# Gated cross-attention and ternary feed-forward block: new instruction orders, and the first and last tiles moved in row halves over two queues

## The chip, the cores and the metric

One core of a Trainium2 chip runs the kernel. The metric is the device time of one execution in microseconds (us), median of several runs. A second number, the span, is the time from the first to the last instruction of one profiled execution. Engines are named as in the profile: PE is TensorE, DVE is VectorE, ACT is ScalarE, POOL is GpSimd, SP is the sync engine, which here only issues DMAs.

## The reference

x is 4 x 256 x 256, the context 4 x 256 x 256, all float32. Cut to what matters:

```python
x = x + tanh(g_xattn) * einsum(quant_act_1x128(layernorm(x)), quant_weight_128x128(ctx))
n = layernorm(x)
h = silu(bit_linear(n, w_gate)) * bit_linear(n, w_up)        # 256 -> 1024
h = ln_weight * h * rsqrt(mean(h * h) + 1e-6)
x = x + tanh(g_ffn) * bit_linear(h, w_down)                   # 1024 -> 256
```

The first product quantises its operands to 8-bit floats, per row and 128 columns for the activations and per 128 x 128 block for the context. bit_linear quantises each row of its input to 8-bit integers by the row's largest absolute value, and each weight matrix to -1, 0, 1 by its mean absolute value.

## The kernel before

The 1024 rows of x are eight tiles of 128 rows, t = 0 to 7; batch b holds tiles 2b and 2b+1. Everything is resident in SBUF. Each engine has one program, written out by hand as a list of calls of small helpers; a helper waits on semaphores, issues one operation or a few, and raises a semaphore. The order of the calls is the order of execution on that engine, so a call that waits holds up all that stands behind it.

- **Loads** (SP, from line 309): x tile 0, x of batch 1 (`load_x`, line 310), the context's first half, the two gates, x of batches 2 and 3, the context's second half, then the three weights and ln_weight. ScalarE issues x tile 1 (line 574).
- **Cross-attention, in two halves i = 0, 1 of four tiles.** VectorE takes statistics (`x_stats` 774, `x_aggr` 778). `centre_x` (ScalarE 583, GpSimd 382, VectorE 782) subtracts the mean; `x_amaxes`, `x_max`, `x_invert` (788 to 802) with GpSimd's `root_1` (376, 378) give the scales, `scale_x` (389) applies them, and `small_x`, `low_x` on VectorE (813, 818) and `halve_x` on ScalarE (595) split the result into three fp8 parts, which TensorE adds and transposes (`turn_x`, 1148). The context goes the same way: `ctx_amax`, `turn_ctx_max` (1134), `ctx_column_max`, `ctx_diagonal`, `spread_ctx_max` (1138), `ctx_clip`, `ctx_invert`, GpSimd's `scale_ctx` (398), then `halve_ctx`, `small_ctx`, `low_ctx` (807, 824, 829), `turn_ctx`, `move_ctx`. `attn` (1184) multiplies; `add_attn` on VectorE (894, 900) scales by `attn_gain` (420, from `ctx_gain` 407 and `x_gains` 413) and adds x. For tiles 6 and 7 ScalarE's `part_attn` (638) and GpSimd's `add_x` (441) take a part.
- **Weights.** `abs_sum` on ScalarE (608), `weight_sum` on TensorE (1144), `weight_scale` and `weight_invert` (866, 871), `round_weights`, `ternary` (VectorE 877, GpSimd 508), `turn_weights` (1201), `move_weights` (ScalarE 627, VectorE 882). `weight_unit` (427) keeps a small scale.
- **Second norm and quantisation.** `x1_stats`, `x1_aggr` (906, 910), `centre_x1` (ScalarE 643, GpSimd 452, VectorE 914), `row_amax2`, GpSimd's `root_2` (446, 448), `row_max2` (927), `row_invert2`, `row_scales`, `quant_2`, `turn_q2`, `move_q2`.
- **Feed-forward, tile by tile.** TensorE `gate` and `up` (1227); ScalarE `gate` (667) makes the silu; VectorE `gated` (948) makes h; `square_sum` (ScalarE 675) and `root_3` (484) the norm; `weigh_h` (GpSimd 479, VectorE 956), `h_amax` (960), `row_max3` (966), `row_invert3`, `quant_3`, `turn_q3` (1256), `move_q3` (ScalarE 691), `down` (1278), then `residual` on VectorE (985), or `scale_down` (697) with GpSimd's `add_x1` (502) for tiles 1 and 2.
- **Stores** (SP, line 343 on): batches 0 to 2 in one DMA each, the last two tiles in one each, each when its y is done.

## Time and profile before

| | us |
|---|---|
| median of 3 runs (lowest, highest) | 75.17 (74.64, 75.23) |
| the profiled execution, its own time | 74.58 |
| its span | 72.8 |

The engines' busy shares of the span are PE 67%, PEld 46%, DVE 85%, ACT 76%, POOL 81%. The profile is read as follows: a time is a start from the span's beginning, a duration that of one operation as the hardware recorded it; the remark in brackets is how long the engine had sat idle before and what ended that; PE is the matmul and PEld its weight load. Neighbouring operations of one line are merged into one row, with their count behind an x.

### The profile page before, as it was taken

How to read it: one execution, taken by the hardware profiler on the slowest of the kernel's cores; microseconds unless marked ns; L12 is line 12 of the kernel's file. 1: busy time of each engine (PE TensorE's matmuls, PEld its weight loads, DVE VectorE, ACT ScalarE, POOL GpSimd, SP SyncE). 2: the span in 40 equal slices, each digit the busy share in tenths (PEclk: the TensorE clock that was granted, in tenths of full speed). 3: DMA queues.
4: the chain of work that ended last, by engine and by line, in shares of the span. 5: the costliest groups of instructions: out<-in, count | busy, mean ns of one | idle time of the engine just before them, and what ended most of it. 6: DMA issues, size and time to landing. Idle time of an engine off the chain costs nothing.

```text
span 72.8 us, 1386 instructions
## 1 busy us (share of the span) xinstructions
PE 49.1 (67%) x400; PEld 33.7 (46%) x400; DVE 62.0 (85%) x155; ACT 55.3 (76%) x84; POOL 58.7 (81%) x89
## 2 busy tenths in 40 slices
PE   0000248999899555546883896939999996959940
PEld 0000028879786464422230542616564744848920
DVE  0197999889789998989999999899999998997440
ACT  3370075998899999694799999999999999973300
POOL 6816838739899998989999998999999989559900
DMA  0889999999200000000000000000000000000185
GB/s 9 285 253 292 336 365 364 347 401 414 104 0 5 9 0 0 5 0 0 0 0 0 5 0 0 0 0 9 0 0 0 0 0 5 0 0 9 62 334 180
DMA packets 5003, 6.90 MB, mean 95 GB/s; under 512 B 260, under 2 KB 3844, under 8 KB 4996
## 3 DMA queue, kind: packets, MB, share of 16 engines
q1 hardware_dynamic: 4852, 6.69, 27.0%
q10 hardware_dynamic: 144, 0.13, 0.5%
q8 instruction: 3, 0.05, 0.3%
q14 instruction: 4, 0.03, 0.1%
HBM read 5.77 MB, written 1.05 MB: 94 GB/s over the span
## 4 chain that ended last, share of the span: by engine, by line
POOL 29%; PE 17%; issue 15%; DVE 15%; DMA 12%; SPq 4%; ACT 4%; POOLq 0%; DVEq 0%
DMA wg_sb<-in_L_ffn_w_gate_dram 12%; POOL hw L479 5%; DVE amax L960 5%; DVE h L948 4%; PE ps_u L1227 4%; PE ps_d L1278 4%; POOL m L448 3%; ACT w_junk L608 3%; POOL c_v L398 3%; POOL x_v L389 3%; PE ps_x L1278 2%; PE ps_g L1227 2%; POOL x1c L452 2%; PE ps_spare L1256 2%; POOL w_tern L508 2%
## 5 line engine op out<-in xcount | busy, mean ns | idle before, releaser
L479 POOL TENSOR_TENSOR hw<-h,lnw 128x1024 f32<-128x1024 f32 x6 | 14.2, 2364 | 0.3 <-DVE m L966 0.2
L948 DVE SCALAR_TENSOR_TENSOR h<-ps_u,row_scale,silu 128x1024 f32<-128x1024 f32 x8 | 10.2, 1278 | 0.4 <-issue 0.4
L667 ACT ACTIVATE silu<-ps_g,row_scale 128x1024 f32<-128x1024 f32 x8 | 8.9, 1111 | 1.1 <-PE ps_g L1227 1.1
L1227 PE MATMUL ps_u<-wuT,q2T 128*128 128x512 f16 x32 | 8.2, 377 | 2.3 <-DVE h L948 2.1
L960 DVE TENSOR_REDUCE amax<-hw 128x1 f32<-128x1024 f32 x8 | 9.7, 1207 | 0.0
L1227 PE MATMUL ps_g<-wgT,q2T 128*128 128x512 f16 x32 | 8.2, 379 | 1.4 <-ACT silu L667 1.4
L675 ACT ACTIVATE h_sq<-h 128x1025 f16<-128x1025 f32 x8 | 8.5, 1066 | 0.1
L1134 PE MATMUL ps_x<-ident_f,c_pmax 128*32 128x128 f32 x4 | 1.2, 414 | 8.7 <-DVE c_pmax L836 8.7
L1278 PE MATMUL ps_d<-wdT,q3T 128*128 128x256 f16 x48 | 6.2, 272 | 1.0 <-DVE y L985 0.7
L691 ACT ACTIVATE q3T<-ps_spare 128x512 f32<-128x512 f32 x8 | 4.9, 608 | 2.4 <-PE ps_spare L1256 2.4
L774 DVE BATCH_NORM_STATS2 bn<-x_sb 128x6 f32<-128x256 f32 x8 | 3.1, 409 | 3.3 <-DMA x_sb<-in_x_dram 3.3
L398 POOL TENSOR_TENSOR c_v<-ctx_sb,c_inv 128x1024 f32<-128x1024 f32 x2 | 4.1, 2046 | 1.5 <-DVE c_inv L854 1.5
L1256 PE MATMUL ps_spare<-ident,q 128*128 128x128 f16 x64 | 4.9, 219 | 0.6 <-POOL q L497 0.6
L1227 PEld LDWEIGHTS ps_u<-wuT,q2T 128*128 128x128 f16 x32 | 2.6, 96 | 5.9 <-issue 3.9
L1278 PEld LDWEIGHTS ps_d<-wdT,q3T 128*128 128x128 f16 x48 | 4.4, 97 | 2.1 <-issue 1.3
L1227 PEld LDWEIGHTS ps_g<-wgT,q2T 128*128 128x128 f16 x32 | 2.7, 97 | 5.0 <-issue 2.7
L1256 PEld LDWEIGHTS ps_spare<-ident,q 128*128 128x128 f16 x64 | 4.0, 98 | 1.9 <-POOL q L497 1.1
L1201 PE MATMUL ps_spare<-ident,w_tern 128*128 128x128 f16 x48 | 4.2, 250 | 0.8 <-ACT wgT L627 0.8
L389 POOL TENSOR_TENSOR x_v<-xc,x_inv 128x1024 f32<-128x1024 f32 x2 | 3.8, 1900 | 1.1 <-DVE x_inv L802 1.0
L497 POOL TENSOR_SCALAR q<-hw,inv 128x1024 f32<-128x1024 f32 x3 | 3.4, 1117 | 1.6 <-DVE inv L972 1.6
L683 ACT ACTIVATE q<-hw,inv 128x1024 f32<-128x1024 f32 x4 | 4.6, 1154 | 0.0
L1201 PEld LDWEIGHTS ps_spare<-ident,w_tern 128*128 128x128 f16 x48 | 3.8, 114 | 1.8 <-DVE w_tern L877 1.2
(129 smaller groups left out, 156.6 us busy)
## 6 DMA issues: line engine op xcount, KB each, us to landing
ctx_sb<-in_ctx_dram SPq DMA_DIRECT2D x2, 512.0 KB, 5.5
wg_sb<-in_L_ffn_w_gate_dram SPq DMA_DIRECT2D x1, 1024.0 KB, 8.4
wu_sb<-in_L_ffn_w_up_dram SPq DMA_DIRECT2D x1, 1024.0 KB, 10.9
wd_sb<-in_L_ffn_w_down_dram SPq DMA_DIRECT2D x1, 1024.0 KB, 11.7
x_sb<-in_x_dram SPq DMA_DIRECT2D x3, 256.0 KB, 4.6
out_dram<-y SPq DMA_DIRECT2D x3, 256.0 KB, 2.0
lnw<-in_L_ffn_ln_weight_dram SPq DMA_DIRECT2D x1, 512.0 KB, 9.8
out_dram<-y SPq DMA_DIRECT2D x2, 128.0 KB, 2.1
```

Source lines behind the costliest of these rows:

```text
L389: pool.tensor_tensor(x_v8[:, ts, :].rearrange("p t (k d) -> p t k d", k=K), xc[:, ts, :].rearrange("p t (k d) -> p t k d", k=K), x_inv[:, ...
L398: pool.tensor_tensor(c_v8[:, cs, :].rearrange("p r (k d) -> p r k d", k=K), ctx_sb[:, cs, :].rearrange("p r (k d) -> p r k d", k=K), c_inv ...
L479: pool.tensor_tensor(hw[:, t % HW_BUFS, :], h[:, t % 3, 0:F], lnw[:, :], ALU.mult).then_inc(s_hw[t], 1)
L667: act.activation(silu[:, t % 2, :], ps_g[:, :], ACT.Silu, scale=row_scale[:, t, GATE:GATE + 1]).then_inc(s_silu, 1)
L675: act.activation(h_sq[:, :], h[:, t % 3, :], ACT.Square, scale=Q_UNIT * F**-0.5, accum_out=sumsq[:, t:t + 1]).then_inc(s_sumsq, 1)
L691: act.activation(q3T[:, t % 2].rearrange("p c m -> p (c m)").bitcast(F32), spare[t % 2], ACT.Copy).then_inc(s_q3T[t], 1)
L948: dve.scalar_tensor_tensor(h[:, t % 3, 0:F], ps_u[:, :], row_scale[:, t, UP:UP + 1], silu[:, t % 2, :], ALU.mult, ALU.mult).then_inc(s_h, 1)
L960: dve.tensor_reduce(amax3[:, t:t + 1], hw[:, t % HW_BUFS, :], AX.X, ALU.max, apply_absolute_value=True).then_inc(s_amax3, 1)
L1201: last = pe.transpose(ps_wT[n][:, c * P:(c + 1) * P], src, ident[:, :])
L1227: last = pe.matmul(ps[:, c * BANK:(c + 1) * BANK], q2T[:, (t // J) % 2, t % J, k, :], wT[:, k, c * BANK:(c + 1) * BANK], start=(k == 0), s ...
L1256: last = pe.transpose(ps_q3T[t % 2][:, c * P:(c + 1) * P], low_half(q3[:, t % 2, c * P:(c + 1) * P]), ident[:, :])
L1278: pe.matmul(ps_down[t], q3T[:, t % 2, c, :], wdT[:, c, :], start=(c == 0), stop=False)
```

## The change

The x tiles 0 and 1 are each loaded as two DMAs of 64 rows: rows 0 to 63 from SP, rows 64 to 127 from ScalarE; each tile's semaphore now counts both halves. The last tile of the output leaves in the same two halves. The order of calls is new on GpSimd, ScalarE, VectorE and TensorE; most calls stay on their engine. Four change engines: centre_x(0) goes from ScalarE to GpSimd, centre_x1(0) from GpSimd to ScalarE, centre_x1(1) from ScalarE to GpSimd, and move_q3(7) from ScalarE to VectorE, which gets a helper for it. The diff, with "..." between its parts:

```diff
...
                 sp.dma_start(x_sb[:, b * J:(b + 1) * J, :], x_v[:, b]).then_inc(d_x[b], 16)
 
             def load_x_tile(j):
-                sp.dma_start(x_sb[:, j, :], x_v[:, 0, j]).then_inc(d_x[0], 16)
+                sp.dma_start(x_sb[0:P // 2, j, :], x_v[0:P // 2, 0, j]).then_inc((d_x[0], d_x_second)[j], 16)
 
             def load_ctx(i):
                 sp.dma_start(ctx_sb[:, i * HB * K:(i + 1) * HB * K, :].rearrange("p (b n) d -> p b n d", n=K),
...
                 sp.dma_start(gates_row[:, 1:2], g_ffn.unsqueeze(0)).then_inc(d_gates, 16)
 
             load_x_tile(0)
+            load_x_tile(1)
             load_x(1)
             load_ctx(0)
             load_gates()
...
                 for t in range(J * b, J * (b + 1)):
                     wait_y(sp, t)
                 sp.dma_start(out_v[:, b], y[:, J * b:J * (b + 1), :]).then_inc(s_out, 16)
-            for j in range(J):
-                wait_y(sp, T - J + j)
-                sp.dma_start(out_v[:, B - 1, j], y[:, T - J + j, :]).then_inc(s_out, 16)
-            sp.wait_ge(s_out, 16 * (B - 1 + J))
+            wait_y(sp, T - 2)
+            sp.dma_start(out_v[:, B - 1, 0], y[:, T - 2, :]).then_inc(s_out, 16)
+            wait_y(sp, T - 1)
+            sp.dma_start(out_v[0:P // 2, B - 1, 1], y[0:P // 2, T - 1, :]).then_inc(s_out, 16)
+            sp.wait_ge(s_out, 16 * (B + 2))
 
         @block.gpsimd
         def _(pool):
...
                 pool.tensor_scalar(w_tern[:, w % 2, :], w_int[:, w % 2, :], 1.0, -1.0, ALU.min,
                                    ALU.max).then_inc(s_wtern[w], 1)
 
+            centre_x(0)
             root_1(0)
+            x_gains(0)
             scale_x(0)
-            x_gains(0)
             scale_ctx(0)
-            ctx_gain(0)
             centre_x(7)
             root_1(1)
-            weight_unit(GATE)
+            ctx_gain(0)
             attn_gain(0)
             scale_x(1)
             scale_ctx(1)
             attn_gain(1)
-            centre_x1(0)
+            weight_unit(GATE)
+            weight_unit(UP)
             ctx_gain(1)
             x_gains(1)
-            weight_unit(UP)
+            weight_unit(DOWN)
             attn_gain(2)
-            weight_unit(DOWN)
+            attn_gain(3)
+            centre_x1(1)
             root_2(0)
-            attn_gain(3)
             round_weights(DOWN)
             row_scales(0)
             root_2(1)
             ternary(DOWN)
+            quant_2(1)
             row_scales(1)
-            quant_2(1)
             add_x(6)
             root_2(2)
             add_x(7)
...
             root_3(0)
             row_scales(2)
             weigh_h(1)
+            centre_x1(7)
             root_2(3)
-            centre_x1(7)
             root_3(1)
             weigh_h(2)
+            root_3(2)
             weigh_h(3)
+            down_gains(0)
             row_scales(3)
-            down_gains(0)
-            root_3(2)
-            down_gains(1)
             root_3(3)
             quant_3(1)
             root_3(4)
+            down_gains(1)
             weigh_h(5)
             down_gains(2)
             root_3(5)
...
 
         @block.scalar
         def _(act):
-            act.dma_start(x_sb[:, 1, :], x_v[:, 0, 1]).then_inc(d_x_second, 16)
+
+            for j in range(J):
+                act.dma_start(x_sb[P // 2:P, j, :], x_v[P // 2:P, 0, j]).then_inc((d_x[0], d_x_second)[j], 16)
             act.preload_act_table(ACT.Silu)
 
             def gates_tanh():
...
                 act.wait_ge(s_dgain, t + 1)
                 act.activation(y[:, t, :], ps_down[t], ACT.Copy, scale=down_gain[:, t:t + 1]).then_inc(s_ya, 1)
 
-            centre_x(0)
             centre_x(1)
             centre_x(2)
             ctx_diagonal(0)
             halve_x(0)
+            gates_tanh()
             centre_x(4)
-            gates_tanh()
             centre_x(5)
+            centre_x(6)
             abs_sum(GATE)
             move_x(0)
-            centre_x(6)
+            ctx_diagonal(1)
             abs_sum(UP)
-            ctx_diagonal(1)
             move_ctx(0)
-            abs_sum(DOWN)
             round_weights(UP)
             move_weights(0)
+            abs_sum(DOWN)
             halve_ctx(1)
             halve_x(1)
-            centre_x1(1)
             move_weights(2)
+            centre_x1(0)
             move_weights(3)
             move_ctx(1)
             quant_2(0)
...
             gate(0)
             part_attn(6)
             centre_x1(4)
+            centre_x1(5)
             part_attn(7)
-            centre_x1(5)
             move_q2(1)
             square_sum(0)
             gate(1)
             quant_2(2)
+            move_weights(4)
+            gate(2)
             centre_x1(6)
-            gate(2)
-            move_weights(4)
             square_sum(1)
             gate(3)
             quant_3(0)
...
             square_sum(3)
             quant_2(3)
             move_down_sums()
+            gate(5)
             move_q3(0)
-            gate(5)
             square_sum(4)
             quant_3(2)
             gate(6)
             square_sum(5)
             move_q3(1)
+            move_q3(2)
             gate(7)
+            scale_down(1)
             quant_3(3)
-            move_q3(2)
-            scale_down(1)
             square_sum(6)
+            scale_down(2)
             move_q3(3)
-            scale_down(2)
             quant_3(5)
             move_q3(4)
             square_sum(7)
             move_q3(5)
             move_q3(6)
-            move_q3(7)
+
+            wait_y(act, T - 1)
+            act.dma_start(out_v[P // 2:P, B - 1, 1], y[P // 2:P, T - 1, :]).then_inc(s_out, 16)
 
         @block.vector
         def _(dve):
             def x_stats(t):
                 if t % J == 0:
-                    dve.wait_ge(d_x[t // J], 16)
+                    dve.wait_ge(d_x[t // J], 32 if t == 0 else 16)
                 elif t == 1:
-                    dve.wait_ge(d_x_second, 16)
+                    dve.wait_ge(d_x_second, 32)
                 dve.bn_stats(bn[:, t, :], x_sb[:, t, :]).then_inc(s_bn, 1)
 
             def x_aggr(t):
...
                 dve.tensor_scalar(q3[:, t % 2, :], hw[:, t % HW_BUFS, :], inv3[:, t, 0:1], MAGIC, ALU.mult,
                                   ALU.add).then_inc(s_q3[t], 1)
 
+            def move_q3(t):
+                dve.wait_ge(s_q3p, t + 1)
+                if t >= 2:
+                    dve.wait_ge(s_dmm, t - 1)
+                dve.tensor_copy(q3T[:, t % 2].rearrange("p c m -> p (c m)").bitcast(F32),
+                                spare[t % 2]).then_inc(s_q3T[t], 1)
+
             def residual(t):
                 dve.wait_ge(s_dmm, t + 1)
                 dve.wait_ge(s_dgain, t + 1)
...
             ctx_amax(0)
             x_stats(4)
             x_stats(5)
+            ctx_column_max(0)
             x_aggr(4)
-            ctx_column_max(0)
             small_x(0)
-            x_aggr(5)
             x_stats(6)
             ctx_clip(0)
-            x_aggr(6)
+            x_aggr(5)
             ctx_invert(0)
             low_x(0)
+            x_stats(7)
+            x_aggr(6)
             ctx_amax(1)
-            x_stats(7)
             halve_ctx(0)
             small_ctx(0)
+            x_aggr(7)
             low_ctx(0)
+            ctx_column_max(1)
+            x_amaxes(1)
             weight_scale(GATE)
-            x_aggr(7)
             weight_invert(GATE)
-            ctx_column_max(1)
+            x_max(1)
             round_weights(GATE)
-            x_amaxes(1)
-            ternary(GATE)
             weight_scale(UP)
-            x_max(1)
             weight_invert(UP)
             x_invert(1)
+            ternary(GATE)
+            add_attn(0)
             ctx_clip(1)
-            add_attn(0)
+            x1_stats(0)
             ctx_invert(1)
+            ternary(UP)
             add_attn(1)
-            x1_stats(0)
+            x1_aggr(0)
             move_weights(1)
-            x1_aggr(0)
-            weight_scale(DOWN)
-            ternary(UP)
             x1_stats(1)
             small_ctx(1)
+            weight_scale(DOWN)
+            x1_aggr(1)
             weight_invert(DOWN)
-            x1_aggr(1)
             low_ctx(1)
             small_x(1)
             low_x(1)
+            add_attn(2)
             row_amax2(0)
-            add_attn(2)
+            x1_stats(2)
             row_max2(0)
-            x1_stats(2)
+            x1_aggr(2)
             row_invert2(0)
-            x1_aggr(2)
             add_attn(3)
             x1_stats(3)
             x1_aggr(3)
...
             gated(0)
             add_attn(6)
             row_amax2(2)
+            add_attn(7)
+            row_max2(2)
             x1_stats(6)
-            row_max2(2)
-            add_attn(7)
             row_invert2(2)
+            x1_stats(7)
             x1_aggr(6)
-            x1_stats(7)
             gated(1)
             h_amax(0)
             x1_aggr(7)
+            move_q2(2)
+            row_max3(0)
             gated(2)
-            row_max3(0)
-            move_q2(2)
             row_invert3(0)
             h_amax(1)
             row_amax2(3)
+            gated(3)
             row_max3(1)
             row_max2(3)
-            gated(3)
+            move_weights(5)
+            row_invert2(3)
+            h_amax(2)
             row_invert3(1)
-            row_invert2(3)
-            move_weights(5)
-            h_amax(2)
             gated(4)
-            h_amax(3)
             row_max3(2)
             move_q2(3)
+            h_amax(3)
             row_invert3(2)
+            row_max3(3)
             gated(5)
-            row_max3(3)
+            row_invert3(3)
             weigh_h(4)
-            row_invert3(3)
             residual(0)
             h_amax(4)
             gated(6)
...
             quant_3(7)
             residual(4)
             residual(5)
+            move_q3(7)
             residual(6)
             residual(7)
 
...
             spread_ctx_max(0)
             spread_gates()
             turn_x(0)
+            turn_ctx_max(1)
             weight_sum(GATE)
-            turn_ctx_max(1)
             turn_ctx(0)
             weight_sum(UP)
             spread_ctx_max(1)
             attn(0)
+            turn_weights(0)
             attn(1)
-            turn_weights(0)
+            attn(2)
             turn_weights(1)
+            turn_weights(2)
+            attn(3)
             weight_sum(DOWN)
-            attn(2)
-            attn(3)
-            turn_weights(2)
             turn_weights(3)
             turn_ctx(1)
             turn_x(1)
...
             attn(5)
             attn(6)
             up(0)
+            turn_q2(1)
             attn(7)
-            turn_q2(1)
             gate(1)
             up(1)
+            turn_weights(4)
             gate(2)
-            turn_weights(4)
+            turn_q2(2)
             up(2)
-            turn_q2(2)
+            turn_weights(5)
             gate(3)
             up(3)
             gate(4)
-            turn_weights(5)
             turn_q3(0)
             up(4)
             sum_down()
             gate(5)
             turn_q2(3)
             up(5)
+            gate(6)
             down(0)
-            gate(6)
             turn_q3(1)
+            turn_q3(2)
             up(6)
             gate(7)
-            turn_q3(2)
             down(1)
             up(7)
+            down(2)
             turn_q3(3)
-            down(2)
             turn_q3(4)
             down(3)
             turn_q3(5)
```

## Rows read from the trace of the kernel before

**Rows 1.** The page: busy us (share of the span) xinstructions of each engine

```profile
PE 49.1 (67%) x400; PEld 33.7 (46%) x400; DVE 62.0 (85%) x155; ACT 55.3 (76%) x84; POOL 58.7 (81%) x89
```

**Rows 2.** Chain that ended last, in order of time: start, us, what (GpSimd's stretch)

```profile
19.20 0.19 POOL w_unit L427
...
45.55 0.49 POOL x1c L452
```

**Rows 3.** Busy us (xinstructions) in 36 to 64.4 us: PE, PEld, DVE, ACT, POOL, clock, DMA

```profile
36.00:64.40 28.40, 23.56 (x178) 13.64 (x178) 27.50 (x54) 28.10 (x46) 25.89 (x31) 1.00 0.00 1
```

**Rows 4.** Timeline of VectorE (start, us, engine, line, what, idle before): first three bn_stats

```profile
3.31 0.75 DVE L774 BATCH_NORM_STATS2 bn<-x_sb 128x6 f32<-128x256 f32 x2 [3.31 <-DMA x_sb<-in_x_dram]
...
4.07 0.41 DVE L774 BATCH_NORM_STATS2 bn<-x_sb 128x6 f32<-128x256 f32 x1
```

**Rows 5.** Line 310, three loads of x pairs: ns min/median/max of issue; to landing

```profile
L310 SPq DMA_DIRECT2D x_sb<-in_x_dram x3: 356/421/432, 1.2 to 3.2; - x3
...
DMA to landing us min/median/max: 2.9/4.6/4.9
```

**Rows 6.** Timeline of GpSimd: scale_x(0) and x_gains(0)

```profile
7.63 1.90 POOL L389 TENSOR_TENSOR x_v<-xc,x_inv 128x1024 f32<-128x1024 f32 x1 [0.99 <-DVE x_inv L802]
...
9.49 0.21 POOL L413 TENSOR_TENSOR x_gain<-x_m,x_inv 128x8 f32<-128x8 f32 x1
```

**Rows 7.** Timeline, first half of the context: low_ctx(0), turn_ctx_max(1), turn_ctx(0)

```profile
14.62 0.68 DVE L829 TENSOR_SCALAR c_parts<-c_parts 128x1024 fp8e4<-128x1024 fp8e4 x1
...
15.19 0.63 PE L1134 MATMUL ps_x<-ident_f,c_pmax 128*32 128x128 f32 x2
...
15.76 2.74 PE L1148 MATMUL ps_u<-ident,c_parts 128*128 128x128 f16 x24
```

**Rows 8.** Timeline: VectorE and GpSimd steps that meet, and their like alone

```profile
10.94 0.67 DVE L818 TENSOR_SCALAR x_parts<-x_parts 128x1024 fp8e4<-128x1024 fp8e4 x1
...
11.17 2.19 POOL L398 TENSOR_TENSOR c_v<-ctx_sb,c_inv 128x1024 f32<-128x1024 f32 x1 [1.48 <-DVE c_inv L854]
...
21.70 1.90 POOL L398 TENSOR_TENSOR c_v<-ctx_sb,c_inv 128x1024 f32<-128x1024 f32 x1
...
23.52 0.69 DVE L877 TENSOR_SCALAR w_tern<-w_int 128x2048 f16<-128x2048 int16 x1
23.56 0.71 POOL L420 TENSOR_TENSOR gain<-c_gain,x_gain 128x8 f32<-128x8 f32 x1
...
29.06 0.20 POOL L420 TENSOR_TENSOR gain<-c_gain,x_gain 128x8 f32<-128x8 f32 x1
```

**Rows 9.** Timeline: small GpSimd steps, and VectorE's row_max2(0)

```profile
27.30 0.19 POOL L427 TENSOR_SCALAR w_unit<-w_mean 128x1 f32<-128x1 f32 x1
...
27.57 0.20 POOL L420 TENSOR_TENSOR gain<-c_gain,x_gain 128x8 f32<-128x8 f32 x1
...
29.12 0.34 DVE L927 TENSOR_SCALAR m<-amax,m 128x1 f32<-128x1 f32 x2 [0.35 <-POOL m L448]
```

**Rows 10.** Timeline: ScalarE and VectorE ahead of the packed stretch

```profile
35.97 0.51 ACT L643 ACTIVATE x1c<-x,mv 128x256 f32<-128x256 f32 x1 [0.42 <-DVE mv L910]
...
36.35 0.18 DVE L910 BATCH_NORM_AGGREGATE mv<-bn 128x2 f32<-128x6 f32 x1
...
36.41 0.63 ACT L638 ACTIVATE x<-ps_spare,gain 128x128 f32<-128x128 f32 x2
...
37.80 1.07 ACT L675 ACTIVATE h_sq<-h 128x1025 f16<-128x1025 f32 x1
```

**Rows 11.** Timeline: silu(2) on ScalarE, gated(2) on VectorE

```profile
41.27 1.09 ACT L667 ACTIVATE silu<-ps_g,row_scale 128x1024 f32<-128x1024 f32 x1
...
42.85 1.29 DVE L948 SCALAR_TENSOR_TENSOR h<-ps_u,row_scale,silu 128x1024 f32<-128x1024 f32 x1
```

**Rows 12.** DMA queues in 70.4 to 72 us: packets, MB, share of 16 engines

```profile
q1 hardware_dynamic: 456, 0.55, 97.4%
```

**Rows 13.** Timeline of VectorE: first products of add_attn(0)

```profile
20.32 0.61 DVE L894 SCALAR_TENSOR_TENSOR x<-ps_u,gain,x_sb 128x128 f32<-128x128 f32 x2 [0.73 <-PE ps_u L1184]
```

## The prediction

> **What bounds the kernel now.** I read four views in this order: the busy times on the page, the chain of work that ended last in order of time, the timeline round each place that the diff touches, and busy time by stretch. Over the whole span VectorE is busy 85%, GpSimd 81%, ScalarE 76% [rows 1], so no engine is the bound by its average. The chain tells more: from 19.20 to 45.55 us it stays almost wholly on GpSimd [rows 2], piece after piece of its written order. What stands in that queue and in which place is therefore time, between those two points. After that VectorE and ScalarE are both packed: from 36.0 to 64.4 us ScalarE works 28.10 of 28.40 us and VectorE 27.50 [rows 3]. A lateness that either takes into this stretch is carried to its end, as there is nothing idle to take it back. So I work out how late GpSimd comes to its first root_2, and from that how late VectorE and ScalarE enter the packed stretch.
>
> **The change part by part.**
>
> *Loads.* Before, the first bn_stats starts at 3.31, when tile 0 lands, the third at 4.07 [rows 4]; the third needs x(1), issued at 1.15, whose landing took 2.9 us, the least of the three [rows 5], that is 4.05. The halves can bring tile 0 sooner, as half the bytes stand ahead of its last row on each queue. But the third bn_stats has no slack against x(1), and x(1) is now one issue further back on SP, 0.42 us by the like issues [rows 5]. The bytes ahead of it are the same, so I take it to land as before. Value 0; from -0.37 (one bn_stats, half of 0.75, earlier) to +0.42 (all of the shift). All later loads stand 0.42 later in SP's queue too; the gate weights are met by a ScalarE that comes later itself, as it now runs tanh and three centres first.
>
> *x_gains(0) ahead of scale_x(0).* Before, scale_x(0) starts at 7.63 and x_gains(0) follows at 9.49 with 0.21 us [rows 6]. Put first, it and its dispatch push scale_x(0), the scale of the context and the context parts back by up to 0.25. What hides it: the context parts end at 15.30 (14.62 + 0.68), but TensorE turns them only at 15.76, since turn_ctx_max(1) starts at 15.19 and stands between [rows 7]. The new order puts turn_ctx_max(1) ahead of weight_sum(GATE), so it runs earlier and that 0.46 is freed; the 0.25 eats half, and weight_sum(GATE), which now stands there behind a later sum of absolute values, the rest. Both together 0; from -0.46 to +0.25. So x_invert(1) ends where it did, at about 19.6. centre_x(0) on GpSimd fills idle time there and takes a ScalarE turn that waits for statistics anyway: 0.
>
> *Ternary steps on VectorE.* ternary(GATE) now follows x_invert(1) directly, which also releases scale_x(1) on GpSimd; ternary(UP) follows ctx_invert(1), which releases scale_ctx(1). Rows show what such a meeting costs: scale_ctx(0), started at 11.17 inside a VectorE fp8 step (10.94 to 11.61), took 2.19 us, scale_ctx(1) took 1.90, so 0.29 more for 0.44 of overlap; attn_gain(1), 0.04 after ternary(UP) began, took 0.71 where attn_gain(3) took 0.20 [rows 8]. The new order pays 0.29 twice and saves the 0.51: +0.07. From -0.51 (no meeting) to +0.87 (both ternaries in full, 2 x 0.69, less 0.51).
>
> The Trainium skill speaks to this. SBUF — State Buffer, section "Who interferes with whom", says that a VectorE instruction in a two-port mode and a GpSimd instruction exclude each other for a whole instruction, whichever was issued first. The stretch of 0.29 for 0.44 here is less than that; by the rule in full the result is the second rival below.
>
> *Small steps on GpSimd ahead of root_2(0).* weight_unit(GATE) stood before scale_x(1) and now stands behind scale_ctx(1); attn_gain(3) stood behind root_2(0) and now ahead. A small step with dispatch costs 0.27 (w_unit 27.30 to gain 27.57) [rows 9]; attn_gain(3) likewise 0.28. Together 0.55; from 0 (they slip in between the locks) to 0.55. One centring in this place is swapped for another: 0 in length, but centre_x1(1) now stands at the end of it, directly ahead of the root. VectorE reached row_max2(0) at 29.12 and had waited 0.35 for the root [rows 9]. The root thus comes 0.07 + 0.55 = 0.62 later; VectorE meanwhile does x1_stats(2) (0.33), which was behind it, so VectorE itself loses only 0.3.
>
> *What ScalarE makes of it.* quant_2(0) starts 0.6 to 0.8 late. Before, ScalarE had idle 0.42 ahead of centre_x1(4) (35.97), then ran part_attn(7) at 36.41 and centre_x1(5) after it, whose statistics (36.35 + 0.18) were there by then [rows 10]. Now centre_x1(5) stands ahead of part_attn(7) and meets its statistics, which come 0.3 later (36.8), so the idle time that should take up the delay is spent waiting: centre_x1(5) (0.51) ends near 37.35, part_attn(7) (0.63) near 38.0, move_q2(1) after both near 38.5, and the first square_sum, at 37.80 before, starts some 0.6 late. VectorE's own 0.3 grows where it waits for ScalarE's silu. I take what enters the packed stretch as the larger of the two, **+0.6**. From 0 (idle time takes it up) to +0.9 (quant_2(0)'s 0.8 and a wait behind it).
>
> *Later moves.* move_weights(4) goes ahead of gate(2) and a centring goes behind it, so silu(2), which ended at 42.36 (41.27 + 1.09), ends later by the difference: one ScalarE step of 1024 columns less one of 256, some 0.5 (1.09 less the 0.51 of a centring) [rows 10, 11]; gated(2) began at 42.85 [rows 11], slack 0.49, and row_max3(0) and move_q2(2) now go ahead of it. 0; up to +0.5. The swaps round down(0), move_q3(2), scale_down(1), quant_3(3) and down_gains(1) move work inside queues that consume it over 0.5 us later: 0, within 0.3 either way.
>
> *End.* move_q3(7) goes to VectorE, between residual(5) and residual(6), where it waited for TensorE: 0. The last tile leaves in two halves, but between 70.4 and 72.0 the one queue keeps the 16 engines 97.4% full [rows 12]; the bytes are the same. A saved piece of issue, -0.05; from -0.2 to +0.1.
>
> **Sum.** 0 + 0 + 0.6 - 0.05, about +0.6 us. The profiled execution took 74.58 (span 72.8 and 1.8 round it): 75.2. It lies 0.6 under the median of the three runs, 75.17, and 0.06 under their lowest. Against the median the same sum gives 75.8; for a run that may lie anywhere between I say **75.7**.
>
> **Rivals.**
>
> *The filled hole stays filled (faster).* VectorE had sat 0.73 us before add_attn(0) at 20.32 [rows 13]. ternary(GATE) now runs in that hole. If GpSimd's small steps slip between VectorE's long ones, so that root_2(0) comes before VectorE asks for it, what counts is the hole (-0.7) and the 0.46 on TensorE in part: -0.9, 74.3 against the median. For it: 0.73 is wide idle time on a packed engine. Against: TensorE's weight_sum(UP) must come first, and GpSimd is the chain there. It decides if row_max2(0) starts before 28.4 (29.12 less the hole).
>
> *The lock in full.* Each ternary stops GpSimd for all that they overlap (0.5 each, not 0.29) and VectorE's ternary(UP) stands behind a scale_x(1) still running (0.3): +0.4 and +0.3 on top of the 0.6, so +1.3, 76.5. For it: the 0.71 for a 0.20 step. Against: 0.29 for 0.44.
>
> *Nothing moves.* The new lateness falls into ScalarE's idle time before 36 and the two orders end alike: 0, within 0.4, 75.2. For it: the same instructions on nearly the same engines, the same drain. Against: the chain on GpSimd.
>
> **How the numbers follow.** Forecast 0.35, faster rival 0.30, lock 0.20, nothing moves 0.15. The measurement tells about 1%, 0.75 us. The forecast, +0.6 with 0.4 either way, gives 0.13 slower and 0.22 same; the lock 0.18 and 0.02; nothing moves 0.13 same, 0.01 slower, 0.01 faster; the faster rival 0.21 faster and 0.09 same. Faster 0.22, same 0.46, slower 0.32. The start and the locks have bounds below zero (-0.37, -0.51) that no case holds; for them I move 0.06 from same to faster: 0.28, 0.40, 0.32. The range takes in the faster rival's middle and the lock's: 74.2 to 76.7; the forecast alone 75.3 to 76.1.
>
> **What would show it.** Right: scale_x(1) and scale_ctx(1) over 2.1 us; row_max2(0) starting 0.4 to 0.9 later than 29.12; ScalarE's first square_sum 0.4 to 0.9 later than 37.80 and its work without holes from there on; the third bn_stats at 4.0 to 4.5; the time from the last residual to the end as before. Wrong: row_max2(0) no later than 29.2, a shorter stretch from 36 to the last residual, or x_invert(1) off 19.6 by over 0.4.

## The result and the profile after

The changed kernel takes 75.32 us (median of 8 runs, 75.25 to 75.7), the kernel before 74.67 (8 runs, 74.32 to 75.23): ratio 1.0079 [1.0049, 1.0109]. The slowdown, 0.65 us, is about the forecast's +0.6, and 75.32 is 0.4 under the 75.7 given. But that the sum came out is luck, as errors cancel in it: the start and the end lost far more than I had put down, the middle won what I had not seen. The profiled executions, 75.57 against 74.58 with spans of 73.8 and 72.8, show where. They lie 0.99 apart where the medians lie 0.65 apart, so the stretches below add up to some 0.3 too much.

Start of a step in both, us, and what each stretch between two of them adds:

| step | before | after | added in the stretch |
|---|---|---|---|
| x_invert(0), VectorE | 7.23 | 8.42 | +1.19 |
| x_invert(1), VectorE | 19.34 | 20.08 | -0.45 |
| row_max2(0), VectorE | 29.12 | 30.27 | +0.41 |
| square_sum(0), ScalarE | 37.80 | 38.82 | -0.13 |
| gated(7), VectorE | 60.34 | 60.94 | -0.42 |
| residual(7), VectorE | 70.00 | 70.60 | 0.00 |
| end of the span | 72.8 | 73.8 | +0.40 |

The page of after, busy time and the granted clock in 40 slices:

```profile
PE 49.9 (68%) x400; PEld 33.7 (46%) x400; DVE 63.1 (86%) x156; ACT 54.2 (73%) x82; POOL 58.5 (79%) x90
...
PEclk9999999999995556999999999999999999999998
```

Against [rows 1], VectorE and GpSimd have one instruction more and ScalarE two fewer: work moved, none was saved.

The timeline of after, DMA issues and the first bn_stats (start, us, engine, line, what, idle before):

```profile
0.71 1.47 SPq L313 DMA_DIRECT2D x_sb<-in_x_dram  x2
0.72 1.20 ACTq L579 DMA_DIRECT2D x_sb<-in_x_dram  x2
...
2.23 0.61 SPq L310 DMA_DIRECT2D x_sb<-in_x_dram  x1
...
3.17 0.43 DVE L780 BATCH_NORM_STATS2 bn<-x_sb 128x6 f32<-128x256 f32 x1 [3.17 <-DMA x_sb<-in_x_dram]
...
3.86 0.43 DVE L780 BATCH_NORM_STATS2 bn<-x_sb 128x6 f32<-128x256 f32 x1 [0.27 <-DMA x_sb<-in_x_dram]
...
5.23 0.43 DVE L780 BATCH_NORM_STATS2 bn<-x_sb 128x6 f32<-128x256 f32 x1 [0.86 <-DMA x_sb<-in_x_dram]
```

The first bn_stats is 0.14 sooner than the 3.31 of before [rows 4], the second now waits for its own halves, and the third is 1.16 later, at 5.23 against 4.07. Its x(1) is issued at 2.23 instead of 1.15, because the two halves ahead of it hold SP's queue for 1.47 us; from issue to landing it takes 3.0 where it took 2.9 [rows 5]. The ten profiles of kernels with the loads of before, before among them, have the third bn_stats at 4.06 to 4.32 and x_invert(0) at 7.23 to 7.50; before is early among them, so of the 1.19 at x_invert(0) at least 0.92 is the change.

The timeline of after, VectorE and GpSimd round the ternary steps and ahead of the root:

```profile
20.08 0.21 DVE L808 RECIPROCAL x_inv<-x_m 128x12 f32<-128x12 f32 x1
20.20 0.63 DVE L883 TENSOR_SCALAR w_tern<-w_int 128x2048 f16<-128x2048 int16 x1
20.46 2.13 POOL L391 TENSOR_TENSOR x_v<-xc,x_inv 128x1024 f32<-128x1024 f32 x1 [1.64 <-DVE x_inv L808]
20.75 0.60 DVE L900 SCALAR_TENSOR_TENSOR x<-ps_u,gain,x_sb 128x128 f32<-128x128 f32 x2
...
22.35 0.79 DVE L883 TENSOR_SCALAR w_tern<-w_int 128x2048 f16<-128x2048 int16 x1
22.58 2.31 POOL L400 TENSOR_TENSOR c_v<-ctx_sb,c_inv 128x1024 f32<-128x1024 f32 x1
...
28.23 0.35 POOL L422 TENSOR_TENSOR gain<-c_gain,x_gain 128x8 f32<-128x8 f32 x2
28.68 0.48 POOL L454 TENSOR_SCALAR x1c<-x,mv 128x256 f32<-128x256 f32 x1
...
30.27 0.34 DVE L933 TENSOR_SCALAR m<-amax,m 128x1 f32<-128x1 f32 x2
```

add_attn(0) (20.75) no longer waits: the 0.73 ahead of it [rows 13] is filled by ternary(GATE). Both scalings are stretched where they meet a ternary step, 2.13 and 2.31 us against 1.90 [rows 8], and the attention gain pair stands ahead of the centring and the root.

The timeline of after, VectorE in the packed stretch, and below it the same place before:

```profile
43.78 0.39 DVE L945 TENSOR_SCALAR q2T<-ps_x 128x512 f16<-128x512 f16 x1
...
44.09 0.20 DVE L972 TENSOR_SCALAR m<-amax,m 128x1 f32<-128x1 f32 x1
44.21 1.27 DVE L954 SCALAR_TENSOR_TENSOR h<-ps_u,row_scale,silu 128x1024 f32<-128x1024 f32 x1
...
46.59 0.67 DVE L926 TENSOR_REDUCE amax<-x1c 128x2 f32<-128x512 f32 x1
47.19 1.27 DVE L954 SCALAR_TENSOR_TENSOR h<-ps_u,row_scale,silu 128x1024 f32<-128x1024 f32 x1
```

```profile
46.13 0.69 DVE L920 TENSOR_REDUCE amax<-x1c 128x2 f32<-128x512 f32 x1 [0.35 <-POOL x1c L452]
46.73 0.20 DVE L966 TENSOR_SCALAR m<-amax,m 128x1 f32<-128x1 f32 x1
46.92 0.34 DVE L927 TENSOR_SCALAR m<-amax,m 128x1 f32<-128x1 f32 x2
47.19 1.28 DVE L948 SCALAR_TENSOR_TENSOR h<-ps_u,row_scale,silu 128x1024 f32<-128x1024 f32 x1
```

gated(2) starts 1.36 later than before [rows 11] and gated(3) at the same 47.19. Between them VectorE no longer waits 0.35 for the centred tile 7, and four small steps that stood between the two now stand ahead of the one (43.78, 44.09) or behind the other.

The timeline of after at the end; then the DMA engines' busy tenths in 71.1 to 73.8 us (40 slices of 0.07 us), and ScalarE's half of the last tile (KB, us from issue to landing):

```profile
70.60 0.48 DVE L998 SCALAR_TENSOR_TENSOR y<-ps_x,down_gain,x 128x256 f32<-128x256 f32 x1 [0.50 <-PE ps_x L1293]
71.11 0.52 SPq L351 DMA_DIRECT2D out_dram<-y  x1
71.12 0.55 ACTq L771 DMA_DIRECT2D out_dram<-y  x1
```

```profile
DMA  9979999698999994145899899851000000000000
...
out_dram<-y ACTq DMA_DIRECT2D x1, 64.0 KB, 2.3
```

From the end of residual(7) to the end of the span it takes 2.72 us, 2.32 before (70.48 to 72.8). The DMA engines fall to one tenth busy near 72.2, before the halves come through; in before the queue kept them 97.4% full up to 72.0 [rows 12].

Ratios below are to the kernel before, run beside each kernel on the same chip, with their 95% intervals. Of oneq only four executions were timed and the profiled one was disturbed, so of its profile only the durations of the issues are used.

### The profile page after: what moved, and what is told of

It is laid out like the page before. It is cut to its first block, busy times and chain, and to the rows that moved or that the text cites. A ratio compares the mean times of both kernels' runs of the same rounds, so it can differ in the third digit from the quotient of the medians.

```text
span 73.8 us, 1389 instructions
## 1 busy us (share of the span) xinstructions
PE 49.9 (68%) x400; PEld 33.7 (46%) x400; DVE 63.1 (86%) x156; ACT 54.2 (73%) x82; POOL 58.5 (79%) x90
## 4 chain that ended last, share of the span: by engine, by line
DVE 45%; PE 16%; issue 15%; POOL 12%; DMA 4%; SPq 2%; ACT 1%; DVEq 1%; POOLq 0%
DVE h L954 7%; DVE amax L966 6%; DVE x L906 4%; DMA x_sb<-in_x_dram 4%; PE ps_u L1241 4%; PE ps_d L1292 4%; DVE x_amax L794 3%; POOL c_v L400 3%; DVE x L900 3%; PE ps_spare L1270 3%; PE ps_x L1292 2%; DVE bn L912 2%; POOL m L450 2%; SPq L313 2%; DVE w_tern L883 2%
## 5 line engine op out<-in xcount | busy, mean ns | idle before, releaser
L481 POOL TENSOR_TENSOR hw<-h,lnw 128x1024 f32<-128x1024 f32 x6 | 13.4, 2238 | 0.0
L1215 PE MATMUL ps_spare<-ident,w_tern 128*128 128x128 f16 x48 | 4.8, 265 | 1.0 <-DVE x L906 0.8
L696 ACT ACTIVATE q3T<-ps_spare 128x512 f32<-128x512 f32 x7 | 4.1, 603 | 1.5 <-PE ps_spare L1270 1.5
L491 POOL TENSOR_SCALAR down_gain<-m,inv,w_unit 128x1 f32<-128x1 f32 x8 | 4.7, 586 | 0.0
```

Source lines behind the costliest of these rows:

```text
L481: pool.tensor_tensor(hw[:, t % HW_BUFS, :], h[:, t % 3, 0:F], lnw[:, :], ALU.mult).then_inc(s_hw[t], 1)
L491: pool.tensor_scalar(down_gain[:, t:t + 1], m3[:, t, 0:1], inv3[:, t, 1:2], w_unit[:, DOWN:DOWN + 1], ALU.mult, ALU.mult).then_inc(s_dgain, 1)
L1215: last = pe.transpose(ps_wT[n][:, c * P:(c + 1) * P], src, ident[:, :])
```

## The experiments

**The change taken apart.** *orders* is after with the loads and stores of before; *loads* and *stores* are before with that edit alone; *loadsback* is after with the loads of before. The edits of loads and stores, in words:

```diff
# loads (the diff's lines 313, 333, 577 to 579, on before)
+load_x_tile(0), load_x_tile(1): rows 0 to 63 on SP; rows 64 to 127 on ScalarE's queue
# stores (lines 348 to 352, 770 to 772, on before)
+out_v[0:P // 2, B - 1, 1] on SP; out_v[P // 2:P, B - 1, 1] on ScalarE's queue
```

> The changed kernel with loads and stores as before: the new orders alone. Theory A (the two DMA edits cost, the orders gain): about 0.993 to 0.985 of the kernel before, some 74.1 us or less; third bn_stats at about 4.1, row_max2(0) before 29.3 us. Theory B (the prediction's: orders cost 0.6 us, DMA edits nothing): 1.008, 75.3 us; row_max2(0) at 29.5 to 30.0.

> The kernel before with the x tiles 0 and 1 in row halves over two queues, nothing else. Theory A: slower by 0.7 to 1.2 us, 1.009 to 1.016, third bn_stats near 5.2 us. Theory B: no change, 0.998 to 1.003, third bn_stats near 4.1 to 4.5.

> The kernel before with the last output tile in row halves over two queues, nothing else. Theory A: the end of the last residual to the end of the span grows from 2.3 to 2.7 us, 1.004 to 1.006. Theory B: -0.2 to +0.1 us, 0.997 to 1.001.

> The changed kernel with only the loads as before (stores still in halves). Theory A: 0.4 us over the orders alone, so about 0.990 to 0.998. Theory B: 1.008, as the changed kernel.

| kernel | median us | ratio | what its profile shows |
|---|---|---|---|
| orders | 74.24 | 0.9956 [0.9926, 0.9985] | row_max2(0) 29.25, square_sum(0) 37.81, gated(3) 46.20, residual(7) 69.67 |
| loads | 75.04 | 1.0069 [1.0039, 1.0098] | third bn_stats 4.96, x_invert(0) 8.15 |
| stores | 75.19 | 1.0067 [1.0031, 1.0104] | 2.73 from the last residual to the end |
| loadsback | 74.54 | 1.0001 [0.9969, 1.0032] | 2.65 from the last residual to the end |

So the orders win 0.4% and each of the two DMA edits loses 0.7%: -0.44 + 0.69 + 0.67 = +0.92%, measured together 0.79%, which the intervals allow. Theory A has the sign right for all three edits, but not the sizes: all four ratios lie outside what it gave, those of orders and loads nearer to 1, those of stores and loadsback above. One profiled execution can mislead here: that of stores has residual(7) at 70.49, 0.49 later than before, though its edit lies behind it. ScalarE's absolute sum of the gate weights starts at 13.12 in it and at 12.62 in before, as their load landed 8.9 us after its issue and not 8.4. So I read the end alone from it, +0.41.

The timeline of loads, issues and the first bn_stats:

```profile
0.71 1.46 ACTq L577 DMA_DIRECT2D x_sb<-in_x_dram  x2
0.72 1.18 SPq L313 DMA_DIRECT2D x_sb<-in_x_dram  x2
1.95 0.58 SPq L310 DMA_DIRECT2D x_sb<-in_x_dram  x1
...
4.96 0.43 DVE L777 BATCH_NORM_STATS2 bn<-x_sb 128x6 f32<-128x256 f32 x1 [0.17 <-DMA x_sb<-in_x_dram]
```

The late x(1) is there without the new orders: it is the load edit's own. Of the 0.92 by which x_invert(0) is late here (8.15), 0.60 is left at x_invert(1) (19.94).

**What makes the halves dear: two queues, or 64 rows?** *cols* issues the same 64 KB pieces on the same queues, as 128 rows of half the columns; *oneq* issues the four 64-row halves on SP alone; *stcols* does the last output tile as *cols* does the loads. All three on before; the cuts leave out the semaphores.

```diff
# cols
+sp.dma_start(x_sb[:, j, 0:P], x_v[:, 0, j, 0:P])
+act.dma_start(x_sb[:, j, P:D], x_v[:, 0, j, P:D])
# oneq
+for rows in (slice(0, P // 2), slice(P // 2, P)):
+    sp.dma_start(x_sb[rows, j, :], x_v[rows, 0, j])
# stcols
+sp.dma_start(out_v[:, B - 1, 1, 0:P], y[:, T - 1, 0:P])
+act.dma_start(out_v[:, B - 1, 1, P:D], y[:, T - 1, P:D])
```

> The kernel before with x tiles 0 and 1 each as two column halves (128 rows of 512 bytes) over the two queues: as many DMAs and bytes as in row halves. If the 64-row form is what is slow to issue: each issue about 0.4 us, the third bn_stats at 4.2 to 4.6, at most 0.3 us slower than before (1.000 to 1.004). If two queues that issue at once hold each other up, or the number of DMAs does it: issues of 0.55 to 0.85, third bn_stats near 5, 1.007.

> The kernel before with the four row halves of x tiles 0 and 1 all on SP, ScalarE issuing none. If the 64-row form is slow in itself: 0.55 us or more per issue, x(1) issued after 2.9 us. If two queues at once do it: about 0.4 us per issue, x(1) issued near 2.4 us. Slower than before in either case, 1.005 to 1.015.

> The kernel before with the last output tile in two column halves (128 rows of 512 bytes) over the two queues. If the 64-row form is what costs at the end too: issues of about 0.4 us, landing 1.9 to 2.1, no change from before (0.997 to 1.003). If ScalarE's queue as such lands late: its half lands 2.2 to 2.4 after issue, 1.004 to 1.007 as with row halves.

Measured: cols 74.64, 1.0029 [0.9987, 1.0071]; oneq 76.51, 1.0257 [1.0189, 1.0325]; stcols 74.62, 1.003 [0.9996, 1.0063]. The groups by line (ns min/median/max of an issue), of after on SP, cols on SP, oneq on SP, and stcols on both queues:

```profile
L313 SPq DMA_DIRECT2D x_sb<-in_x_dram x2: 577/710/842, 0.7 to 1.3; - x2
```

```profile
L313 SPq DMA_DIRECT2D x_sb<-in_x_dram x2: 383/400/416, 0.7 to 1.2; - x2
```

```profile
L314 SPq DMA_DIRECT2D x_sb<-in_x_dram x4: 549/582/596, 0.7 to 2.6; - x4
```

```profile
L350 SPq DMA_DIRECT2D out_dram<-y x1: 332/332/332, 70.5 to 70.5; - x1
...
L769 ACTq DMA_DIRECT2D out_dram<-y x1: 374/374/374, 70.5 to 70.5; - x1
```

With 128 rows a piece of 64 KB is issued in 0.33 to 0.46 us, whichever queue. With 64 rows it takes 0.55 to 0.60 where only one queue works and 0.52 to 0.86 where two do. So the shape alone makes the halves dear. The two longest, 0.84 (after, SP) and 0.86 (loads, ScalarE), occur only where both queues issue row halves at once; what makes them longer still is not shown. The x(1) that follows two 64-row halves on SP takes 0.58 to 0.61 to issue, behind column halves 0.42. In cols the third bn_stats is at 4.45, so up to 0.38 of the delay is the extra issue in SP's queue, and the other 0.5 of loads (4.96) goes with the row halves. In stcols the end takes 2.40 us from the last residual: of the 2.73 in stores, 0.33 is the shape. Neither cols nor stcols is shown to differ from before. The time of oneq lies above the 1.005 to 1.015 expected of it; how its late loads come to cost that much is not shown.

**The middle: which order gives what.** Four edits of *orders*, each taking one thing back, on VectorE (*tern*), GpSimd (*x1c7*, *pool_small*) and TensorE (*pe_swap*). *pe_swap_again* is the kernel of pe_swap in a second profiled execution.

```diff
# tern: VectorE
 round_weights(GATE)
+ternary(GATE)
 weight_scale(UP), weight_invert(UP), x_invert(1)
-ternary(GATE)
# x1c7: GpSimd
 weigh_h(1)
-centre_x1(7)
 root_2(3)
+centre_x1(7)
# pool_small: GpSimd
 attn_gain(0)
+weight_unit(GATE)
 scale_x(1), scale_ctx(1), attn_gain(1)
-weight_unit(GATE)
...
-attn_gain(3)
 centre_x1(1), root_2(0)
+attn_gain(3)
# pe_swap: TensorE
-turn_ctx_max(1)
 weight_sum(GATE)
+turn_ctx_max(1)
```

> The new orders alone, with VectorE's ternary(GATE) ahead of weight_scale(UP) and x_invert(1) again. If it was what stood ahead of x_invert(1): that step 0.4 to 0.65 us later than in the orders alone (11.67 after x_invert(0) there), scale_x(1) back at 1.90 us instead of 2.12, so GpSimd 0.2 to 0.4 late at row_max2(0), time 0 to 0.4 us over the orders alone (0.995 to 1.001). If not: x_invert(1) unchanged, time as the orders alone or 0.2 us under.

> The new orders alone, with GpSimd's centre_x1(7) behind root_2(3) again. If its place is what takes VectorE's idle time before row_amax2(3) (0.35 us before) away: that wait is back and gated(3) starts 0.3 to 0.9 us later, time 0.2 to 0.5 us over the orders alone (0.998 to 1.002). If not: as the orders alone, 0.993 to 0.998.

> The new orders alone, with GpSimd's weight_unit(GATE) ahead of scale_x(1) and attn_gain(3) behind root_2(0), as before. If the prediction's term of 0.55 us is real and carried to the end: row_max2(0) 0.3 to 0.55 us earlier and the time 0.3 to 0.5 us under the orders alone, 0.989 to 0.992 of before. If it is hidden later: 0.993 to 0.997.

> The new orders alone, with weight_sum(GATE) ahead of turn_ctx_max(1) on TensorE again. If this swap is what brings x_invert(1) forward (19.06 against 19.34 us): turn_ctx(0) starts later or its products stay long, x_invert(1) at 19.4 to 19.8, 0.2 to 0.5 us over the orders alone (0.998 to 1.002 of before). If not: as the orders alone, 0.993 to 0.998.

> The kernel of pe_swap once more, for a second profile: its 12 times fell into two groups, 74.02 to 74.44 (5) and 74.65 to 75.11 (7), and the first profile, 74.02 with a span of 72.2, is of the lower one. Theory: what parts the groups is the pace of one stretch that no order sets, from x_invert(0) to x_invert(1), where the same 24 products of turn_ctx(0) took 1.5 us in some profiles and 2.74 in others; then a run of the upper group (span about 73.2) has turn_ctx(0) at 2.4 to 2.8 us, x_invert(0) to x_invert(1) at 12.0 to 12.6 instead of 11.68, and from x_invert(1) on every stretch as in the first profile within 0.1 us. Rival: the swap on TensorE makes x_invert(1) wait in some runs for weight_sum(GATE) or the context's maximum; then VectorE shows a wait on TensorE ahead of the scales of the gate weights or of x_invert(1). A second run of the lower group, near 74.1, would tell nothing more.

| kernel | median us | ratio | x_invert(0) to (1) | to row_max2(0) | to square_sum(0) | to gated(7) |
|---|---|---|---|---|---|---|
| before | | 1 | 12.11 | 9.78 | 8.68 | 22.54 |
| orders | 74.24 | 0.9956 [0.9926, 0.9985] | 11.67 | 10.19 | 8.56 | 22.17 |
| tern | 74.84 | 1.0052 [1.0025, 1.0078] | 12.39 | 10.02 | 8.55 | 22.15 |
| x1c7 | 74.80 | 1.0042 [1.0012, 1.0071] | 11.67 | 10.19 | 8.57 | 22.53 |
| pool_small | 73.97 | 0.9929 [0.9901, 0.9956] | 11.66 | 9.75 | 8.77 | 22.14 |
| pe_swap | 74.74 | 1.0017 [0.9975, 1.0059] | 11.68 | 10.18 | 8.55 | 22.13 |
| pe_swap_again | 75.02 (one run) | | 12.53 | 10.21 | 8.56 | 22.17 |

Each of the first three edits moves mainly one column. The ratios of tern and x1c7 lie 0.4% and 0.2% above what was expected, that of pool_small between its two cases. The timeline of tern, VectorE ahead of x_invert(1):

```profile
18.92 0.69 DVE L876 TENSOR_SCALAR w_tern<-w_int 128x2048 f16<-128x2048 int16 x1
...
19.79 0.21 DVE L801 RECIPROCAL x_inv<-x_m 128x12 f32<-128x12 f32 x1
```

ternary(GATE) ahead of x_invert(1) costs its own length, +0.72, and takes back the meeting with scale_x(1) (1.90 again); 0.52 of it is left at residual(7), 70.19 against 69.67. The timelines of x1c7 and of orders, VectorE between gated(2) and gated(3):

```profile
46.12 0.69 DVE L919 TENSOR_REDUCE amax<-x1c 128x2 f32<-128x512 f32 x1 [0.31 <-POOL x1c L452]
46.72 1.27 DVE L947 SCALAR_TENSOR_TENSOR h<-ps_u,row_scale,silu 128x1024 f32<-128x1024 f32 x1
```

```profile
45.61 0.67 DVE L919 TENSOR_REDUCE amax<-x1c 128x2 f32<-128x512 f32 x1
46.20 1.27 DVE L947 SCALAR_TENSOR_TENSOR h<-ps_u,row_scale,silu 128x1024 f32<-128x1024 f32 x1
```

With centre_x1(7) behind root_2(3) again the wait of before is back, and with it the 22.5 us of before: this one move makes the whole gain of the packed stretch. The four small steps, which in x1c7 still stand in their new places, add nothing to it. The timeline of pool_small, round_weights(GATE) on VectorE, GpSimd ahead of scale_x(1), and row_max2(0):

```profile
17.50 1.29 DVE L860 TENSOR_SCALAR w_int<-wg_sb,w_inv 128x2048 int16<-128x2048 f32 x1
...
17.80 1.04 POOL L427 TENSOR_SCALAR w_unit<-w_mean 128x1 f32<-128x1 f32 x1
19.35 2.12 POOL L389 TENSOR_TENSOR x_v<-xc,x_inv 128x1024 f32<-128x1024 f32 x1 [0.52 <-DVE x_inv L801]
...
28.72 0.33 DVE L926 TENSOR_SCALAR m<-amax,m 128x1 f32<-128x1 f32 x2
```

weight_unit(GATE) lies in GpSimd's idle time there (1.64 us in after, 0.52 left here). It takes 1.04 us where it took 0.19 in before [rows 2]: it began inside round_weights(GATE) and ended 0.05 after it. The stretch to row_max2(0) is 0.44 shorter than in orders; 0.30 of it reaches the last residual. pool_small has the lowest time of the study and is faster than before, as its interval lies under 1; it overlaps that of orders.

pe_swap looked like no change in its first profile, 74.02, but its 12 times run to 75.11. The second profile, 75.02, is of the upper kind. The timelines of pe_swap and of pe_swap_again, ScalarE's absolute sum of the gate weights, TensorE's two steps behind it, and the VectorE step that reads the second:

```profile
12.86 1.91 ACT L609 ACTIVATE w_junk<-wg_sb 128x2048 f16<-128x2048 f32 x1
...
14.92 0.38 PE L1151 MATMUL ps_d<-w_abs,ones 128*128 128x1 f32 x2 [0.42 <-ACT w_junk L609]
...
15.23 0.41 PE L1141 MATMUL ps_x<-ident_f,c_pmax 128*32 128x128 f32 x2
...
15.68 0.28 DVE L842 TENSOR_REDUCE c_cmax<-ps_x 32x1 f32<-32x128 f32 x1 [0.30 <-PE ps_x L1141]
```

```profile
13.32 1.91 ACT L609 ACTIVATE w_junk<-wg_sb 128x2048 f16<-128x2048 f32 x1 [0.39 <-DMA wg_sb<-in_L_ffn_w_gate_dram]
...
15.38 0.58 PE L1151 MATMUL ps_d<-w_abs,ones 128*128 128x1 f32 x2 [0.85 <-ACT w_junk L609]
...
15.89 0.63 PE L1141 MATMUL ps_x<-ident_f,c_pmax 128*32 128x128 f32 x2
...
16.56 0.28 DVE L842 TENSOR_REDUCE c_cmax<-ps_x 32x1 f32<-32x128 f32 x1 [1.15 <-PE ps_x L1141]
```

My theory for the second profile, that only the pace of turn_ctx(0) parts the runs, falls; the rival holds. turn_ctx(0) does take 2.58 us here and 1.51 in the first, but the whole delay at x_invert(1) stands ahead of it, in the step that reads turn_ctx_max(1). With weight_sum(GATE) first, turn_ctx_max(1) stands behind the landing of the gate weights (9.1 us from issue here, 8.7 in the first), and VectorE behind turn_ctx_max(1): 0.46 of the 0.88 is the landing, the rest TensorE's slower pace in the two steps (0.58 and 0.63 against 0.38 and 0.41). With the order of the change VectorE has no wait at that place in any profile (orders, after, tern, x1c7, pool_small, loadsback). The order of before has the same tie: in stores, where that load took 8.9 us, x_invert(0) to (1) is 12.49 and not 12.11. So the swap is worth between nothing and 0.9 us, run by run; the 0.6% between the ratios of orders and pe_swap fits that.

## Why the prediction's sum held and most of its steps did not

By its own signs the path of the prediction was wrong. row_max2(0) came 1.15 later and square_sum(0) 1.02, both beyond 0.9; x_invert(1) ended at 20.29 and not 19.6; the packed stretch, from square_sum(0) to the last residual, took 31.78 us and not 32.20.

*Loads, put at 0 (-0.37 to +0.42): the largest miss.* Measured +1.19 at x_invert(0), outside my bounds. I saw that the third bn_stats had no slack, but took the price of a half from issues of 128 rows (0.42), and then put the step at nothing because the bytes ahead are the same. The landing went with the issue: 2.8 to 3.0 us behind it in before, cols, loads and after alike. And two halves hold the queue 1.47 us where one whole tile held it 0.4. With column halves the step would have been +0.38, within the bounds and not 0.

*x_invert(1) "ends where it did, at about 19.6": missed.* Without the load edit it starts at 19.06 and not 19.34, 0.44 less from x_invert(0); in after that gain hides inside a late start (20.08). The step that stood ahead of x_invert(1), ternary(GATE), was priced only for the lock in its new place, not for the 0.7 that it frees in the old; tern shows it. The swap on TensorE was weighed as 0.46 of order, and is a release from the landing of the gate weights.

*The locks, +0.07: about right.* The scalings took 0.23 and 0.41 longer (0.29 each put down), against the 0.51 saved, so +0.13; pool_small, with both meetings and without the small steps, needs 9.75 us where before needed 9.78. But a meeting is no fixed 0.29. scale_x(1) began with 0.37 of its ternary left and grew by 0.23, scale_ctx(1) with 0.56 left and grew by 0.41, and in [rows 8] 0.44 left gave 0.29: each time GpSimd's step grew by all that was left of VectorE's but 0.14 to 0.15. So the 0.29 for 0.44 spoke less against the lock rival than I took it to. What fell is that rival's size: 0.64 on GpSimd and not 1.0, and 0.1 on VectorE (ternary(UP) 0.79, in [rows 8] 0.69) and not 0.3. The Trainium skill's SBUF — State Buffer, section "Who interferes with whom", has a VectorE instruction in a two-port mode and a GpSimd instruction exclude each other for a whole instruction. The traces of these steps agree but for the first 0.15.

*Small steps ahead of the root, +0.55: right in place, 0.1 too large.* Orders adds 0.41 in this stretch, pool_small takes 0.44 back.

*What ScalarE makes of it, +0.6 entering the packed stretch: missed.* In orders square_sum(0) starts at 37.81, as before (37.80): behind x_invert(1) the orders lose 0.41 up to row_max2(0) and win back 0.12 up to square_sum(0), and the 0.44 gained ahead of x_invert(1) hides what is left. So the lateness made between x_invert(1) and the packed stretch is 0.29 and not 0.6. In after it is +1.02 late; against orders the lateness is 1.03 at x_invert(0) and 1.01 here, so it is the loads'. The order in front of it does cost something: from centre_x1(4) to square_sum(0) ScalarE takes 1.98 us in orders (from 35.83) where it took 1.83 (from 35.97 [rows 10]).

*"Nothing idle to take it back": missed.* The busy shares were as high as I said, and still 0.4 came back, as VectorE's one wait on another engine in the stretch, 0.35 for centre_x1(7), went away. The timeline of before shows that wait (46.13, above); I had read the stretch by its sum, 27.50 of 28.40 [rows 3], and not asked what the 0.9 was: that 0.35, 0.39 ahead of gated(7), which after still has, and smaller pieces.

*End, -0.05 (-0.2 to +0.1): missed.* +0.40, with ScalarE's 64-row half landing 2.3 us after its issue where the whole tile took 1.9. As with the loads I had reasoned from the bytes, which are the same; the column halves of stcols land after 1.8 and 2.0.

*The rivals.* "The filled hole" was right in its mechanism, ternary(GATE) in VectorE's 0.73, and in the sign for the orders alone (-0.3 us by the medians, not -0.9). Its point of decision, row_max2(0) before 28.4, was not reached (29.25), nor without the small steps (28.72). "Nothing moves", 75.2 within 0.4, has 75.32 in it too, but by luck: gains and losses of 0.4 to 1.2 cancel, and it is not lateness falling into idle time. The DMA edits, which I had given no rival, then turned a gain of 0.4% into a loss of 0.8%.

The Trainium skill's DMA: Bandwidth & Descriptors, section "Issuing engines are not separate DMA queues", says that issuing from several engines saves only the time of the issue itself. The runs agree: cols and stcols, split over two queues at the usual price of an issue, gain nothing (1.0029 and 1.003). Here the split lost even that time, as each half cost more to issue than the whole tile.

## What to carry to other kernels

Before a DMA is split, price the issue in the shape that it will have, and count everything behind it in the queue: the first tile came a little sooner and the load that mattered 1.2 us later. When a step moves, price the place that it leaves as well as the one it goes to, and ask whether what stood behind it waited for a load. In a packed stretch look for the one wait on another engine, as that is the time an order can win, and put small steps where their engine is waiting anyhow.

## What was not expected of the hardware

A DMA over 64 partitions was issued in 0.52 to 0.86 us and one over 128 in 0.33 to 0.46, at the same 64 KB; why is not shown. In after the granted clock was 0.50 of full speed (1.2 of 2.4 GHz) from 23 to 26 us, where before had 1.00; the stretch from x_invert(1) to row_max2(0) took 10.19 us in after at a mean of 0.67 and 10.19 in orders at 0.83, so there the clock cost nothing. turn_ctx(0), 24 products of 128 columns, took 2.74 us before, 2.43 in after, 1.97 in orders and 1.50 in loadsback; what sets it was not tried. The same load of the gate weights landed 7.5 to 9.1 us after an issue at 4.15 to 4.17 in five profiles with the same loads (loadsback 7.5, before 8.4, pe_swap 8.7, stores 8.9, pe_swap_again 9.1), and in the two profiles of pe_swap's kernel the time follows it.
